# Softplus of the scan inputs, chunk by chunk under one activation table set

## The chip, the cores and the metric

One core of one Trainium2 chip. The metric is the device time of one execution in microseconds (us), the median of the runs shown. Before the change it is 799.05 us over 3 runs (798.55 to 800.51).

## What is computed

Two transformer-like layers over 2048 tokens of width 128, in fp32. Each layer is a normalised mixer followed by a normalised mixture of experts (8 experts, the best two for each token), both with gates and shifts from a small modulation product. The mixer of layer 0 is a selective scan, and the change lies mostly in what leads up to it:

```
u     = silu(conv(u) + conv_b)                  # 256 channels
delta = softplus(dt @ W_dt + b_dt)
h     = exp(delta*A) * h + (delta*u) * B        # step by step, 16 states for each channel
y     = sum over states of h * C
```

Before each of the four sublayers stands `_layernorm(x) = (x - mean) / sqrt(var + 1e-5)`, which is then scaled and shifted. The mixer of layer 1 is a kernelised (exponential-feature) attention.

## The kernel before, in words

Activations lie with the 128 channels on the partitions and the 2048 tokens along the free axis. The tokens are worked in 4 chunks (`NC`) of 512 (`CH`). The 256 inner channels are two halves (`HV = 2`), so `u`, `delta`, `rg` and `vmax` are tiles of 128 x 2 x 2048. The program is a row of blocks. In a block each engine has its own list of instructions, written out by hand, and semaphores order them across engines. An engine runs its list strictly in order, and between two blocks all engines meet.

**The norm** (`layernorm`, used as `a0` ahead of the scan inputs, `f0` ahead of the first experts, `a1` ahead of the attention). TensorE makes the means (L143), VectorE subtracts them (L158), ScalarE squares (L173), TensorE makes the variances (L150). ScalarE then takes four logarithms (L177), four exponentials with scale -0.5 (L182, this is 1/sqrt), VectorE multiplies (L163), and ScalarE scales and shifts into `h` (L187). Ahead of all this, a 1-element Ln at L170 is issued while ScalarE has nothing to do. The norm `f0` ends with the routing products of TensorE over `h` (L302), `a1` with work of VectorE on the attention weights (L1326 to L1331), and `a0` with the exponential of `A_log` (L803) and the modulation vectors of layer 1. The fourth norm, `f1`, lies inside the attention block (class `ChunkNorm`) and takes a chunk's Ln and Exp one right after the other (L236, L238).

**The scan inputs** (`scan_inputs`). For each chunk: the input product (L891), the convolution on VectorE (L986 to L994), Silu (L935), the products for dt, B and C (L876) and for delta (L882). Softplus is taken as max(v, 0) + ln(1 + exp(-|v|)): ScalarE writes |v| into `delta` (L919), VectorE max(v, 0) into `vmax` (L980). After the loop over the chunks, ScalarE goes over four pieces of 128 x 1024, a half of the channels by half of the tokens each, with Exp, and then over the four again with Ln (both L945). VectorE adds `vmax` to the pieces (L1007), and the product of u and delta is made for pieces 0 and 1 by GpSimd (L969) and for pieces 2 and 3 by VectorE (L1010).

**The scan** (`scan`) is the block behind it. ScalarE makes exp(delta*A) (L1120), TensorE spreads B over the partitions (L1076), VectorE makes the input term (L1174) and the scan itself (L1188), GpSimd multiplies by C (L1149), TensorE adds up (L1084).

ScalarE's functions come in table sets. Loads (ACT_TABLE_LOAD) are placed by the compiler ahead of a function that the current set lacks. One load is written by hand, L1419, which picks `natural_log_exp_and_others` ahead of the attention's features.

Of the kernel before, what the change touches and what calls it, by code (L numbers as in the profile page):

```python
# [11 lines left out]
ALU = mybir.AluOpType  # L12
ACT = mybir.ActivationFunctionType
# [4 lines left out]
T = 2048  # L18
CH = 512
NC = T // CH  # L20
# [3 lines left out]
HV = DI // P  # L24
# [16 lines left out]
def build(nc, a, out):  # L41
    top = ExitStack()
    with top:
        def sb(name, shape, dt=F32, on=top, **kw):
            return on.enter_context(nc.sbuf_tensor(name, shape, dt, **kw))
# [3 lines left out]
        def sem(name):  # L49
            live.append(nc.alloc_semaphore(name))  # L50
            return live[-1]
# [21 lines left out]
        ones = sb("ones", [P, P])  # L73
        ln_eps = sb("ln_eps", [P, 1])
        spare = sb("spare", [P, 1])
# [31 lines left out]
        def layernorm(tag, layer, shift_col, scale_col, loads=(), beside=None):  # L107
# [4 lines left out]
            with ctx:  # L112
                xc = sb(f"xc_{tag}", [P, T], on=ctx)
                sq = sb(f"sq_{tag}", [P, T], on=ctx)
                mean_ready = sem(f"mean_ready_{tag}")
                centred = sem(f"centred_{tag}")
                squared = sem(f"squared_{tag}")
                var_ready = sem(f"var_ready_{tag}")
                log_ready = sem(f"log_ready_{tag}")
                rstd_ready = sem(f"rstd_ready_{tag}")  # L120
                normed = sem(f"normed_{tag}")
                h_ready = sem(f"h_ready_{tag}")


                def also(key, *args):
                    if beside and key in beside:
                        beside[key](*args)

                block = ctx.enter_context(nc.Block())

                @block.sync
                def _(sp):
                    issue(sp, loads)
                    also("sp", sp)

                @block.gpsimd
                def _(pool):
                    also("pool", pool)

                @block.tensor  # L140
                def _(pe):
                    for c in range(NC):
                        pe.matmul(PS[:, c * CH:(c + 1) * CH], mean_w[:], x[:, c * CH:(c + 1) * CH],  # L143
                                  start=True, stop=True).then_inc(mean_ready, 1)
                    if beside and "pe_mid" in beside:
                        pe.wait_ge(centred, 2)
                        beside["pe_mid"](pe)
                    for c in range(NC):
                        pe.wait_ge(squared, c + 1)
                        pe.matmul(PS[:, (NC + c) * CH:(NC + c + 1) * CH], mean_w[:], sq[:, c * CH:(c + 1) * CH],  # L150
                                  start=True, stop=True).then_inc(var_ready, 1)
                    also("pe_end", pe, h_ready)

                @block.vector
                def _(dve):
                    for c in range(NC):
                        dve.wait_ge(mean_ready, c + 1)
                        dve.tensor_tensor(xc[:, c * CH:(c + 1) * CH], x[:, c * CH:(c + 1) * CH], PS[:, c * CH:(c + 1) * CH],  # L158
                                          ALU.subtract).then_inc(centred, 1)
                    also("dve_mid", dve)  # L160
                    for c in range(NC):
                        dve.wait_ge(rstd_ready, c + 1)
                        dve.tensor_tensor(xc[:, c * CH:(c + 1) * CH], xc[:, c * CH:(c + 1) * CH], sq[:, c * CH:(c + 1) * CH],  # L163
                                          ALU.mult).then_inc(normed, 1)
                    also("dve_end", dve)

                @block.scalar
                def _(act):

                    act.activation(spare[:], ones[:, 0:1], ACT.Ln)  # L170
                    for c in range(NC):
                        act.wait_ge(centred, c + 1)
                        act.activation(sq[:, c * CH:(c + 1) * CH], xc[:, c * CH:(c + 1) * CH],  # L173
                                       ACT.Square).then_inc(squared, 1)
                    for c in range(NC):
                        act.wait_ge(var_ready, c + 1)
                        act.activation(sq[:, c * CH:(c + 1) * CH], PS[:, (NC + c) * CH:(NC + c + 1) * CH], ACT.Ln,  # L177
                                       bias=ln_eps[:]).then_inc(log_ready, 1)
                    for c in range(NC + 2):
                        if c < NC:  # L180
                            act.wait_ge(log_ready, c + 1)
                            act.activation(sq[:, c * CH:(c + 1) * CH], sq[:, c * CH:(c + 1) * CH], ACT.Exp,  # L182
                                           scale=-0.5).then_inc(rstd_ready, 1)
                        if c >= 2:
                            act.wait_ge(normed, c - 1)
                            tok = slice((c - 2) * CH, (c - 1) * CH)
                            act.activation(h[:, tok], xc[:, tok], ACT.Identity,  # L187
                                           bias=mod[:, layer, shift_col:shift_col + 1],
                                           scale=mod[:, layer, scale_col:scale_col + 1]).then_inc(h_ready, 1)
                    also("act_end", act)  # L190
# [625 lines left out]
        u = sb("u", [P, HV, T], on=sc)  # L816
        rg = sb("rg", [P, HV, T], on=sc)
        delta = sb("delta", [P, HV, T], on=sc)
# [4 lines left out]
        def scan_inputs():  # L823
# [3 lines left out]
            with ctx:  # L827
# [20 lines left out]
                v_abs = sem("v_abs")  # L848
                v_max = sem("v_max")
                soft_exp = sem("soft_exp")  # L850
                soft_ln = sem("soft_ln")
                delta_ready = sem("delta_ready")
# [8 lines left out]
                        sp.dma_start(bc_dram[:, tok], bc[:, tok]).then_inc(bc_stored, 16)  # L861
                    sp.wait_ge(bc_stored, 16 * NC)

                pieces = [lambda v, j=j, t=t: v[:, j, t:t + T // 2] for j in range(HV) for t in (0, T // 2)]
                POOL_SHARE = 2

# [33 lines left out]
                def _(act):  # L902
# [35 lines left out]
                    with act.Fori(1, NC) as c:  # L938
                        chunk(c, True)
                    after(NC - 1)  # L940
                    for step, (func, kw) in enumerate(((ACT.Exp, dict(scale=-1.0)), (ACT.Ln, dict(bias=ones[:, 0:1])))):
                        for k, piece in enumerate(pieces):

                            act.wait_ge(*((v_abs, HV * NC) if step == 0 else (soft_exp, k + 1)))
                            act.activation(piece(delta), piece(delta), func,  # L945
                                           **kw).then_inc(soft_exp if step == 0 else soft_ln, 1)

                @block.gpsimd
                def _(pool):
                    pool.memset(ur[:, :, 0:KW - 1], 0.0).then_inc(pad_ready, 1)  # L950
                    pool.sem_inc(split_step, 4)

                    with pool.Fori(0, NC) as c:
                        tok = ds(c * CH, CH)
                        pool.wait_ge(bc_ready, 2 * c + 4)
                        pool.tensor_tensor(bc_rest[:], bc[:, tok], bc_split[0:2 * NS, tok],
                                           ALU.subtract).then_inc(split_step, 1)
                        pool.wait_ge(split_step, 4 * c + 5)
                        one = ones[0:2 * NS, 0:1].broadcast_to([2 * NS, CH])
                        pool.tensor_tensor(bc_mid[:], bc_rest[:], one, ALU.mult).then_inc(split_step, 1)  # L960
                        pool.tensor_tensor(bc_split[32:32 + 2 * NS, tok], bc_rest[:], one,
                                           ALU.mult).then_inc(split_step, 1)
                        pool.wait_ge(split_step, 4 * c + 7)
                        pool.tensor_tensor(bc_split[64:64 + 2 * NS, tok], bc_rest[:], bc_mid[:],
                                           ALU.subtract).then_inc(split_step, 1)
                        pool.wait_ge(split_step, 4 * c + 8)
                    for k, piece in enumerate(pieces[:POOL_SHARE]):
                        pool.wait_ge(delta_ready, k + 1)
                        pool.tensor_tensor(piece(u), piece(u), piece(delta), ALU.mult)  # L969

                @block.vector
                def _(dve):
# [32 lines left out]
                    for k, piece in enumerate(pieces):  # L1005
                        dve.wait_ge(soft_ln, k + 1)
                        dve.tensor_tensor(piece(delta), piece(delta), piece(vmax), ALU.add).then_inc(delta_ready, 1)  # L1007
                    for k, piece in list(enumerate(pieces))[POOL_SHARE:]:
                        dve.wait_ge(delta_ready, k + 1)
                        dve.tensor_tensor(piece(u), piece(u), piece(delta), ALU.mult)  # L1010

# [858 lines left out]
```

## Time and profile before

| | us |
|---|---|
| median of the runs | 799.05 |
| the profiled execution | 798.74 |
| its span on the core | 796.90 |
| norm a0 and the loads ahead of it | 0 to 26.1 |
| scan inputs, chunk loop | 26.1 to 63.8 |
| scan inputs, softplus and products of u and delta | 63.8 to 83.0 |
| scan | 83.0 to 302.0 |
| norm f0 | 302.0 to 321.0 |
| experts, layer 0 | 321.0 to 471.1 |
| norm a1 | 471.1 to 492.5 |
| attention with norm f1 | 492.5 to 659 |
| experts, layer 1 | 659 to 796.9 |

The span is the time from the first to the last instruction that the profiler saw, and 1.84 us of the execution lie outside it. PE is TensorE (PEld its weight loads), DVE VectorE, ACT ScalarE, POOL GpSimd, SP the engine that issues most transfers. The busy shares over the whole span are PE 70%, DVE 65%, POOL 55% and ACT 44%. They are averages over stages with different limits.

### The profile page before, as it was taken

How to read it: one execution, taken by the hardware profiler on the slowest of the kernel's cores; microseconds unless marked ns; L12 is line 12 of the kernel's file. 1: busy time of each engine (PE TensorE's matmuls, PEld its weight loads, DVE VectorE, ACT ScalarE, POOL GpSimd, SP SyncE). 2: the span in 40 equal slices, each digit the busy share in tenths (PEclk: the TensorE clock that was granted, in tenths of full speed). 3: DMA queues.
4: the chain of work that ended last, by engine and by line, in shares of the span. 5: the costliest groups of instructions: out<-in, count | busy, mean ns of one | idle time of the engine just before them, and what ended most of it. 6: DMA issues, size and time to landing. Idle time of an engine off the chain costs nothing. (4 is left out here: it accounts for less than half of the span.)

```text
span 796.9 us, 8281 instructions
## 1 busy us (share of the span) xinstructions
PE 561.2 (70%) x2238; PEld 347.8 (44%) x2238; DVE 519.4 (65%) x834; ACT 351.3 (44%) x595; POOL 438.9 (55%) x348
## 2 busy tenths in 40 slices
PE   6681477775777677459999664999597832877772
PEld 3230122222222224337777433888357721766661
DVE  3574999999999973833443254899949746333333
ACT  4776544343443426223333245688653531322332
POOL 2065599898997981037777402787300002477770
PEclk9895689999999998569999957999797975899995
DMA  4000545433345317701111232200000010111115
GB/s 122 4 7 3 117 108 114 97 106 105 100 105 111 98 48 217 211 23 51 51 54 49 63 79 88 71 0 0 0 1 0 14 41 20 30 54 51 50 49 166
DMA packets 43975, 53.40 MB, mean 67 GB/s; under 512 B 6304, under 2 KB 28896, under 8 KB 43552
## 3 DMA queue, kind: packets, MB, share of 16 engines
q1 hardware_dynamic: 38944, 42.70, 19.6%
q0 software_dynamic: 4992, 10.23, 4.3%
q8 instruction: 19, 0.31, 0.2%
q14 instruction: 20, 0.16, 0.1%
HBM read 44.39 MB, written 8.52 MB: 66 GB/s over the span
## 5 line engine op out<-in xcount | busy, mean ns | idle before, releaser
L1084 PE MATMUL PS<-prod,ident 128*128 128x512 f32 x256 | 135.1, 658 | 37.3 <-POOL prod L1149 32.9
L1149 POOL TENSOR_TENSOR prod<-st,cs 128x1024 f32<-128x1024 f32 x64 | 149.0, 2351 | 17.5 <-DVE st L1188 17.5
L1188 DVE TENSOR_TENSOR_SCAN st<-PS,st,db 128x512 f32<-128x512 f32 x128 | 156.0, 1275 | 0.0
L1120 ACT ACTIVATE PS<-delta,a_neg 128x512 f32<-128x512 f32 x128 | 88.1, 691 | 113.9 <-DVE st L1188 113.9
L539 POOL DMA_INDIRECT xb_f<-h_rows_f,src_f x78 | 75.5, 968 | 60.6 <-DVE src_f L636 37.5
L446 PE MATMUL PS<-expert_w,xt_f 128*128 x312 | 103.3, 456 | 0.1
L547 POOL DMA_INDIRECT y_rows_f<-ob_f,dest_f x78 | 76.9, 985 | 47.6 <-DVE ob_f L663 29.3
L1084 PEld LDWEIGHTS PS<-prod,ident 128*128 128x128 f32 x256 | 50.2, 206 | 98.3 <-POOL prod L1149 51.0
L504 ACT ACTIVATE sg_f<-PS 128x352 f32<-128x352 f32 (+1 forms) x78 | 33.1, 424 | 118.4 <-PE PS L446 118.4
L658 DVE TENSOR_TENSOR hid_f<-sg_f,PS 128x352 f32<-128x352 f32 (+1 forms) x78 | 36.8, 472 | 73.3 <-PE PS L446 52.7
L446 PEld LDWEIGHTS PS<-expert_w,xt_f 128*128 128x128 f32 x312 | 55.9, 199 | 16.3 <-issue 2.8
L1475 POOL TENSOR_TENSOR half<-sq 128x512 f32<-128x512 f32 x32 | 41.4, 1292 | 31.4 <-ACT sq L1438 30.3
L463 PE MATMUL PS<-expert_w,hidt_f 128*128 x390 | 57.1, 277 | 1.6 <-DVE ob_f L663 1.6
L439 PE MATMUL PS<-ident,xb_f 128*128 128x128 f32 x78 | 25.4, 325 | 41.8 <-DMA xb_f<-h_rows_f,src_f 24.4
L1174 DVE TENSOR_TENSOR db<-u,PS 128x1024 f32<-128x1024 f32 x44 | 53.1, 1206 | 1.3 <-PE PS L1076 1.3
L529 POOL MEMSET cum_f<- 128x1 f32 x2 | 0.2, 98 | 93.7 <-POOLq L1529 77.5
L463 PEld LDWEIGHTS PS<-expert_w,hidt_f 128*128 128x128 f32 x390 | 50.2, 193 | 2.3 <-issue 2.3
L1076 PE MATMUL PS<-bc_split,sel 96*128 96x512 bf16 x44 | 19.0, 432 | 45.0 <-DVE db L1174 24.7
L651 DVE COPY xt_f<-PS 128x128 f32<-128x128 f32 x78 | 22.5, 288 | 39.5 <-PE PS L439 39.2
L511 ACT ACTIVATE hidt_f<-PS 128x384 f32<-128x384 f32 (+1 forms) x78 | 34.1, 438 | 30.3 <-PE PS L454 30.3
L1137 POOL TENSOR_TENSOR db<-u,bb 128x1024 f32<-128x1024 f32 x20 | 47.2, 2358 | 0.0
L663 DVE COPY ob_f<-PS 128x128 f32<-128x128 f32 x78 | 22.8, 292 | 27.2 <-PE PS L463 27.2
(276 smaller groups left out, 1040.8 us busy)
## 6 DMA issues: line engine op xcount, KB each, us to landing
cs<-bc_rows SPq DMA_DIRECT2D x64, 256.0 KB, 3.5
bb<-bc_rows SPq DMA_DIRECT2D x20, 256.0 KB, 4.4
yb_f<-y_rows_f SPq DMA_DIRECT2D x16, 256.0 KB, 5.0
expert_w<-in_w SPq DMA_DIRECT2D x2, 1408.0 KB, 7.9
expert_w<-in_w SPq DMA_DIRECT2D x4, 512.0 KB, 9.4
h_rows_f<-rows_f SPq DMA_DIRECT2D x8, 256.0 KB, 2.3
expert_w<-in_w SPq DMA_DIRECT2D x2, 1024.0 KB, 5.9
xb_f<-h_rows_f,src_f POOLq DMA_INDIRECT x78, 2.5
```

The lines of the kernel that those rows point to most:

```text
L446: pe.matmul(bank(GU_BANK + b % RH * 2 + j)[:, 0:width], xt[:, b % RT, :], w[:, ds(expert[b], width)], start=True, stop=True).then_inc(done, 1)
L463: mm = pe.matmul(bank(OUT_BANK)[:, 0:P], hidt[:, b % RH, k * P:(k + 1) * P], w2[:, ds(expert[b] + k * P, P)], start=(k == 0), stop=(k == K ...
L539: pool.indirect_dma_start(xb[:, b % RX, :], None, h_rows, bass.IndirectOffsetOnAxis(ap=src[:, b:b + 1], axis=0)).then_inc(gathered[b % RX] ...
L547: pool.indirect_dma_start(y_rows, bass.IndirectOffsetOnAxis(ap=dest[:, b:b + 1], axis=0), ob[:, b, :], None).then_inc(scattered, 16)
L658: dve.tensor_tensor(hid[:, b % RH, 0:width], sg[:, b % RH, :], bank(GU_BANK + b % RH * 2 + 1)[:, 0:width], ALU.mult).then_inc(hid_ready, 1)
L1084: mm = pe.matmul(bank(Y_BANK + j), ident[:], prod[:, n % RP, j, :], start=(n == 0), stop=(n == NS - 1))
L1120: act.activation(bank(DA_BANK + (n % RA) * HV + j), delta[:, j, c * CH:(c + 1) * CH], ACT.Exp, scale=a_neg[:, j, n:n + 1]).then_inc(da_rea ...
L1137: pool.tensor_tensor(db[:, n % RB], u[:, :, c * CH:(c + 1) * CH], bb[:, g % RBB, :].unsqueeze(1).broadcast_to([P, HV, CH]), ALU.mult).then ...
L1149: pool.tensor_tensor(prod[:, n % RP], st[:, n], cs[:, n % RC, :].unsqueeze(1).broadcast_to([P, HV, CH]), ALU.mult).then_inc(prod_ready, 1)
L1174: dve.tensor_tensor(db[:, n % RB], u[:, :, c * CH:(c + 1) * CH], bank(B_BANK).unsqueeze(1).broadcast_to([P, HV, CH]), ALU.mult).then_inc(d ...
L1188: dve.tensor_tensor_scan(st[:, n, j, :], bank(DA_BANK + (n % RA) * HV + j), db[:, n % RB, j, :], initial=st[:, n, j, CH - 1:CH], op0=ALU.m ...
L1475: pool.tensor_tensor(half[:, s], sq[:, s, :, 0:DH // 2], sq[:, s, :, DH // 2:DH], ALU.add).then_inc(half_ready[s], 1)
```

## The change

It has two parts. In every `layernorm` the 1-element Ln gives way to a hand-written load of the set `natural_log_exp_and_others`. In `scan_inputs` the same set is loaded by hand ahead of softplus, the four pieces become the four chunks (both halves of the channels, 512 tokens), ScalarE does Exp and Ln of a chunk before it goes to the next, and VectorE adds `vmax` and makes the product with u for each chunk in turn. GpSimd makes no product of u and delta any more.

```diff
@@ layernorm, ScalarE
-                    act.activation(spare[:], ones[:, 0:1], ACT.Ln)
+                    act.preload_act_table_set("natural_log_exp_and_others")
@@ scan_inputs
-                pieces = [lambda v, j=j, t=t: v[:, j, t:t + T // 2] for j in range(HV) for t in (0, T // 2)]
-                POOL_SHARE = 2
+                pieces = [lambda v, c=c: v[:, :, c * CH:(c + 1) * CH] for c in range(NC)]
@@ scan_inputs, ScalarE
-                    for step, (func, kw) in enumerate(((ACT.Exp, dict(scale=-1.0)), (ACT.Ln, dict(bias=ones[:, 0:1])))):
-                        for k, piece in enumerate(pieces):
-
-                            act.wait_ge(*((v_abs, HV * NC) if step == 0 else (soft_exp, k + 1)))
-                            act.activation(piece(delta), piece(delta), func,
-                                           **kw).then_inc(soft_exp if step == 0 else soft_ln, 1)
+                    act.preload_act_table_set("natural_log_exp_and_others")
+                    act.wait_ge(v_abs, HV * NC)
+                    for k, piece in enumerate(pieces):
+                        act.activation(piece(delta), piece(delta), ACT.Exp, scale=-1.0).then_inc(soft_exp, 1)
+                        act.wait_ge(soft_exp, k + 1)
+                        act.activation(piece(delta), piece(delta), ACT.Ln, bias=ones[:, 0:1]).then_inc(soft_ln, 1)
@@ scan_inputs, GpSimd
-                    for k, piece in enumerate(pieces[:POOL_SHARE]):
-                        pool.wait_ge(delta_ready, k + 1)
-                        pool.tensor_tensor(piece(u), piece(u), piece(delta), ALU.mult)
@@ scan_inputs, VectorE
                     for k, piece in enumerate(pieces):
                         dve.wait_ge(soft_ln, k + 1)
                         dve.tensor_tensor(piece(delta), piece(delta), piece(vmax), ALU.add).then_inc(delta_ready, 1)
-                    for k, piece in list(enumerate(pieces))[POOL_SHARE:]:
                         dve.wait_ge(delta_ready, k + 1)
                         dve.tensor_tensor(piece(u), piece(u), piece(delta), ALU.mult)
```

## Rows read from the trace of the kernel before

**Rows 1.** Busy time of a stretch: length, PE, PEld, DVE, ACT, POOL, clock, DMA, GB/s.

```profile
63.80:83.00 19.20, 0.00 (x0) 0.00 (x0) 11.94 (x7) 10.72 (x10) 9.49 (x5) 0.50 0.00 0
```

**Rows 2.** Timeline of the softplus stretch: start, length, engine, line, idle before, releaser.

```profile
63.80 1.28 ACT L945 ACT_TABLE_LOAD   x1
...
65.09 3.89 ACT L945 ACTIVATE delta<-delta 128x1024 f32<-128x1024 f32 x4
...
70.30 4.27 ACT L945 ACTIVATE delta<-delta,ones 128x1024 f32<-128x1024 f32 x4
71.55 8.92 DVE L1007 TENSOR_TENSOR delta<-delta,vmax 128x1024 f32<-128x1024 f32 x4 [6.99 <-ACT delta L945]
72.86 6.54 POOL L969 TENSOR_TENSOR u<-u,delta 128x1024 f32<-128x1024 f32 x2 [5.85 <-DVE delta L1007]
80.40 2.35 DVE L1010 TENSOR_TENSOR u<-u,delta 128x1024 f32<-128x1024 f32 x2
```

**Rows 3.** Lengths in ns (least/median/most), first and last start: lines 945, 1007, 1010.

```profile
L945 ACT ACTIVATE delta<-delta x4: 1039/1040/1056, 65.1 to 67.9; 128x1024 f32<-128x1024 f32 x4
L945 ACT ACTIVATE delta<-delta,ones x4: 1133/1135/1147, 70.3 to 73.4; 128x1024 f32<-128x1024 f32 x4
...
L1007 DVE TENSOR_TENSOR delta<-delta,vmax x4: 1218/2290/3367, 71.5 to 77.1; 128x1024 f32<-128x1024 f32 x4
...
L1010 DVE TENSOR_TENSOR u<-u,delta x2: 1211/1212/1212, 80.4 to 81.5; 128x1024 f32<-128x1024 f32 x2
```

**Rows 4.** Timeline of the start of the scan.

```profile
83.01 1.28 ACT L1120 ACT_TABLE_LOAD   x1 [8.45 <-PEq L827]
...
84.05 1.22 DVE L1174 TENSOR_TENSOR db<-u,PS 128x1024 f32<-128x1024 f32 x1 [1.30 <-PE PS L1076]
84.31 3.13 ACT L1120 ACTIVATE PS<-delta,a_neg 128x512 f32<-128x512 f32 x5
...
85.30 1.28 DVE L1188 TENSOR_TENSOR_SCAN st<-PS,st,db 128x512 f32<-128x512 f32 x1
```

**Rows 5.** Timeline of ScalarE in norm a0.

```profile
17.56 0.69 ACT L177 ACTIVATE sq_a<-PS,ln_eps 128x512 f32<-128x512 f32 x1 [0.17 <-PE PS L150]
18.27 1.28 ACT L182 ACT_TABLE_LOAD   x1
19.56 1.67 ACT L182 ACTIVATE sq_a<-sq_a 128x512 f32<-128x512 f32 x3
```

**Rows 6.** Timeline of norm f0.

```profile
313.72 7.00 PE L302 MATMUL PS<-wg,h 128*128 128x8 f32 x32 [4.46 <-ACT h L187]
314.10 2.21 ACT L187 ACTIVATE h<-xc_f,mod 128x512 f32<-128x512 f32 x3
```

**Rows 7.** Table loads by line: busy us, ns of one, idle before, releaser.

```profile
L182 ACT ACT_TABLE_LOAD x3 | 3.8, 1283 | 0.1
...
L1419 ACT ACT_TABLE_LOAD x1 | 1.3, 1283 | 1.0 <-PEq L112 1.0
```

**Rows 8.** Timeline of ScalarE in the fourth norm, f1, inside the attention.

```profile
622.26 0.68 ACT L236 ACTIVATE sq_f<-PS,ln_eps 128x512 f32<-128x512 f32 x1
622.97 0.63 ACT L238 ACTIVATE sq_f<-sq_f 128x512 f32<-128x512 f32 x1
```

**Rows 9.** Timeline of VectorE where one instruction waits for the one before it.

```profile
36.40 0.75 DVE L994 SCALAR_TENSOR_TENSOR cv<-ur,conv_w,taps 128x512 f32<-128x512 f32 x1 [0.23 <-DVE taps L989]
...
321.34 0.29 DVE L573 TENSOR_REDUCE stat_f<-lg 128x16 f32<-128x128 f32 x1
321.67 0.29 DVE L574 TENSOR_TENSOR eq_f<-lg,stat_f 128x128 f32<-128x128 f32 x1
```

**Rows 10.** TensorE in norm f0 by stretches, and products of 64 columns at the upper clock.

```profile
312.00:312.40 0.40, 0.00 (x0) 0.00 (x0) 0.40 (x1) 0.40 (x2) 0.00 (x0) 1.00 1.15 348
...
312.80:313.20 0.40, 0.00 (x0) 0.00 (x0) 0.40 (x2) 0.40 (x2) 0.00 (x0) 0.50 1.18 309
...
477.26 1.89 PE L1305 MATMUL PS<-pt,wkt 128*128 128x64 f32 x16
```

## The prediction

> **What bounds the kernel now.** I read the page first, for the shares of busy time, and then the busy time by stretches, because the change lies in places that last 20 us each and an average over 797 us says nothing of them. In the stretch of softplus TensorE does nothing, and VectorE, ScalarE and GpSimd are each busy for about half of the time [rows 1]: no engine is full, so the stretch is a chain. The timeline shows its links [rows 2]. ScalarE loads a table, takes four Exp, loads another table (the gap from 68.98 to 70.30), takes four Ln. VectorE idles 6.99 us until the first Ln has landed, since all four Exp stand ahead of it. Then VectorE adds and GpSimd multiplies at the same time, and both are slow: the add takes 1218 ns where it runs alone and up to 3367 ns beside GpSimd, the median being 2290 [rows 3]. VectorE ends at 82.75 (80.40 and 2.35), and the scan's block starts at 83.01 [rows 2, 4].
>
> In the norms the chain is ScalarE's own at one point: the last Ln ends at 18.25, the load of the other set starts at 18.27, and the first Exp at 19.56 [rows 5]. The load stands there in each of the three norms, 1283 ns every time [rows 7], and in f0 TensorE waits 4.46 us for the result [rows 6].
>
> **Softplus, step by step.** The load at 63.80 stays where it is, now written by hand, and the first Exp still starts at 65.09. For one chunk ScalarE takes Exp 1.040, then the wait for its own result, then Ln 1.135 [rows 3]. Such a wait inside a straight list costs little: Ln starts at 622.26, lasts 0.68, and Exp, which waits for it, starts at 622.97, 0.03 later [rows 8]. The first Ln ends at 65.09 + 1.04 + 0.03 + 1.135 = 67.30. The next Exp waits for nothing, so it overlaps with the Ln by 0.09 (four Exp take 3.89, so their starts are (3.89 - 1.04)/3 = 0.95 apart) [rows 2, 3]. A chunk costs ScalarE 1.04 + 0.03 + 1.135 - 0.09 = 2.12 us.
>
> VectorE starts 0.115 after the first Ln, as it does now (71.55 against 70.30 + 1.135), at 67.41. GpSimd's earlier work, the split of B and C, ends at 67.0 (72.86 less its 5.85 of idle time) [rows 2], and after the change nothing of GpSimd lies beside VectorE, so I take the lengths of instructions that run alone: add 1.218, product 1.212 [rows 3]. The product waits for its own add: 0.03 by the straight list of the routing (321.34 + 0.29 to 321.67), 0.23 by the loop of the convolution [rows 9]. These are the two ends; I take 0.03, because this list is straight as well. The next add overlaps with the product by 0.07 (two products take 2.35 against 2 x 1.212). A chunk costs VectorE 1.218 + 0.03 + 1.212 - 0.07 = 2.39 us, more than ScalarE's 2.12, so VectorE is the bound from its first add. It ends at 67.41 + 4 x 2.39 + 0.07 = 77.04 in place of 82.75: **5.7 us saved**. The new wait on ScalarE has the remaining chunks queued behind it, and VectorE waits for them, but with 0.27 us of slack in each chunk. If waits cost 0.23 on VectorE, 0.8 us of this is lost; if the product could overlap its add fully, 0.4 would be gained. The pieces are strided over the two halves now, which costs nothing: the same shape over u in the scan takes 1.22 [rows 4].
>
> **The scan's first load.** With the joint set current, the load at 83.01 should go. It is worth nothing. The first scan starts at 85.30, and what lands last ahead of it is VectorE's own input term, 84.05 + 1.22 = 85.27; the first exp(delta*A) was there at 84.31 + 0.69 = 85.00 [rows 4]. That term waits for TensorE's spread of B (the releaser in its row), which no table touches. The transfers of B and C in the scan keep their place at the start of the block. Where the input term were faster, the load would be next, with 0.3 us between them.
>
> **The norms.** The load at L170 stays as a load, in time that ScalarE idles; the 1-element Ln behind it goes, and with it nothing of the path. The load ahead of L182 goes. The Exp then follows the last Ln with the overlap of 0.09, at 18.16 in place of 19.56: 1.40 us. Behind it stand VectorE's product, ScalarE's scaling and, in f0, TensorE's routing products, in a1 VectorE's work on the weights, in a0 the exponential of A; each of them waits for this chain and moves as a whole. Three norms give 3 x 1.40 = **4.2 us**. The lower end is the bare load, 3 x 1.28 = 3.8. L1419 keeps its load, at the start of a block, where ScalarE has nothing to do until the attention's first products are made.
>
> The Trainium skill (ScalarE: Activation LUTs, What ACT_TABLE_LOAD costs) puts a drain of about 1.38 us beside each load, 2.66 us for a switch. The norms would then give 8.0 and the whole 785.0. The trace has no room for it: from the end of Ln to the start of Exp pass 1.31 us, load included [rows 5], so I give that way no chance of its own.
>
> **The sum.** 5.7 + 4.2 + 0 = 9.9 us. The profiled execution took 798.74 us, of which 796.90 are its span; less 9.9 it is **788.8 us**. The median of the runs is 0.3 above that execution, well inside their spread of 2 us.
>
> **Rivals.** *The clock holds in norm f0* (a faster end of the same change). TensorE's clock was still granted at 1.00 (2.4 GHz) at 312.0 and at 0.50 (1.2 GHz) from 312.8, TensorE being idle since 309.26 (313.72 less 4.46); the routing products began at 313.72 and ran at the lower level, 7.00 us for 32 [rows 6, 10]. After the change they begin 1.4 us sooner, at about 312.3, before that fall. At the upper level 16 products of 64 columns took 1.89 us, 0.12 each [rows 10]. The last h lands at 316.31 now; at 0.12 each, the eight products that wait for it would end 1.0 later, at 317.3, and not at 320.72. This end is 3.4 us sooner, over and above the 1.4, and the time would be 785.4. Against it: in the whole of those 7 us the clock did not rise, so these small products may not hold it either. The Trainium skill (TensorE: Matmul & The Clock Gate, What's actually happening) says that the throttled state is the default and activity releases it, which fits. Some part of this gain is likely, the whole is not. Chance 0.14.
>
> *The norms give nothing*: something else becomes late, for instance transfers of the norm's weights. For: VectorE and TensorE idle only by the chain of ScalarE here, so it would have to be a thing that the timeline doesn't show. Time 798.74 - 5.7 = 793.0. Chance 0.05.
>
> *The loads multiply* (slower). If a set is not seen as joint where the load is written by hand, each change from Exp to Ln reloads. In softplus a chunk then costs ScalarE 1.28 + 1.04 + 1.28 + 1.135 + 0.03 = 4.77, the last Ln ends at 63.80 + 4 x 4.77 = 82.9, and the last add and product at 85.5: 2.7 later than now; the norms keep their loads. 801.4 us. It decides from the sixth load in softplus on (63.80 + 4 x 2.2 + 6 x 1.28 + 2.5 for the last add and product is 82.8). Against it: behind the hand-written L1419 Ln and Exp follow each other in f1 with no load between [rows 8], though L1419 loads once [rows 7]. Chance 0.03. That only some of the loads go, so that the change half does what it says, leaves about no difference: 0.02.
>
> **How the numbers follow.** The forecast has 0.76. Its own ends are 0.4 down and 0.8 + 0.4 up, and the runs of one kernel lie up to 1.5 above their median. With most of the clock's case taken in at the low side, the range is 786.0 to 791.2. A measurement of this kernel can tell about 0.3% (2.4 us) from no change. The forecast, the clock and the idle norms are all faster by more than that, 0.95; same 0.02; slower 0.03.
>
> **What would show it.** In the new profile: one load at L945's place and none at L182 and L1120; the first add near 67.4 less the 1.4 of a0; adds and products of 1.22 each with no longer one among them; softplus over 13.2 us after the last |v|; each norm 1.4 us shorter. A product of VectorE over 1.3 us, an idle time of VectorE between chunks, or a load between Exp and Ln would show a step wrong. A total that differs by more than 2 us while these stretches agree would lie in the clock, in the routing products first.

## The result, and the profile after

The changed kernel takes 785.71 us (median of 6 runs, 783.98 to 790.98), the kernel before in the same comparison 798.8 us. The ratio is 0.9852, 95% interval 0.9822 to 0.9881, which is 9.5 to 14.2 us on 798.8. The sum of the prediction, 9.9 us, lies in this interval near its small end; the median itself is 0.3 us below the predicted range. With the six runs of after_again, below, the changed kernel has twelve, and their median is 787.2, inside the range. The profiled execution took 788.17 us, 10.6 less than that of before, and its span 786.40 in place of 796.90. The lines below carry the new numbers: from L864 on they are one to five less than before.

The timeline of the changed kernel in the softplus stretch, beside [rows 2]:

```profile
62.49 1.28 ACT L940 ACT_TABLE_LOAD   x1
...
63.78 1.06 ACT L943 ACTIVATE delta<-delta 128x1024 f32<-128x1024 f32 x1
64.55 1.15 POOL L963 TENSOR_TENSOR bc_split<-bc_rest,bc_mid 32x512 f32 x1 [0.17 <-POOL bc_split L960]
64.87 1.15 ACT L945 ACTIVATE delta<-delta,ones 128x1024 f32<-128x1024 f32 x1
65.93 1.04 ACT L943 ACTIVATE delta<-delta 128x1024 f32<-128x1024 f32 x1
66.12 1.23 DVE L1003 TENSOR_TENSOR delta<-delta,vmax 128x1024 f32<-128x1024 f32 x1 [2.87 <-ACT delta L945]
67.00 1.15 ACT L945 ACTIVATE delta<-delta,ones 128x1024 f32<-128x1024 f32 x1
67.38 1.22 DVE L1005 TENSOR_TENSOR u<-u,delta 128x1024 f32<-128x1024 f32 x1
...
68.53 1.22 DVE L1003 TENSOR_TENSOR delta<-delta,vmax 128x1024 f32<-128x1024 f32 x1
...
69.78 1.23 DVE L1005 TENSOR_TENSOR u<-u,delta 128x1024 f32<-128x1024 f32 x1
...
70.92 1.22 DVE L1003 TENSOR_TENSOR delta<-delta,vmax 128x1024 f32<-128x1024 f32 x1
...
72.17 1.23 DVE L1005 TENSOR_TENSOR u<-u,delta 128x1024 f32<-128x1024 f32 x1
73.31 1.22 DVE L1003 TENSOR_TENSOR delta<-delta,vmax 128x1024 f32<-128x1024 f32 x1
74.57 1.23 DVE L1005 TENSOR_TENSOR u<-u,delta 128x1024 f32<-128x1024 f32 x1
76.05 0.34 SPq L1058 DMA_DIRECT2D cs<-bc_rows  x1
```

One load stands here, the first add begins 3.63 us behind its start (predicted 67.41 - 63.80 = 3.61), a chunk costs VectorE 2.39 to 2.41 (66.12 to 68.53 is the longest) and it ends at 75.80, 13.31 behind the load (predicted 13.24, before 18.95). No instruction of VectorE is slow, and it never idles between chunks. GpSimd's split of B and C ends at 65.70, 0.4 us ahead of the first add; this matters in an experiment below.

The same kernel in norm a0 (beside [rows 5]) and at the start of the scan (beside [rows 4]):

```profile
17.16 0.69 ACT L177 ACTIVATE sq_a<-PS,ln_eps 128x512 f32<-128x512 f32 x1 [0.17 <-PE PS L150]
17.74 1.66 ACT L182 ACTIVATE sq_a<-sq_a 128x512 f32<-128x512 f32 x3
...
76.08 2.52 ACT L1115 ACTIVATE PS<-delta,a_neg 128x512 f32<-128x512 f32 x4 [3.67 <-PEq L827]
...
77.10 1.22 DVE L1169 TENSOR_TENSOR db<-u,PS 128x1024 f32<-128x1024 f32 x1 [1.30 <-PE PS L1071]
...
78.35 1.28 DVE L1183 TENSOR_TENSOR_SCAN st<-PS,st,db 128x512 f32<-128x512 f32 x1
```

From the start of the last Ln to the first Exp pass 0.58 us in place of 2.00: 1.42 saved. From the scan's first instruction to its first scan step pass 2.30 us (76.05 to 78.35) in place of 2.29: the load that is gone there gave nothing.

Stretches of one profiled execution each, in us, taken from the timelines as the time from the first instruction of a block to the first of the next (softplus from the start of the last |v|, so it holds 0.7 more than when counted from the table load):

| | a0 | chunk loop | softplus | scan | f0 | experts 0 | a1 | features | rest of attention | experts 1 | span |
|---|---|---|---|---|---|---|---|---|---|---|---|
| before | 17.5 | 37.0 | 19.9 | 219.1 | 18.9 | 150.1 | 21.6 | 78.3 | 78.5 | 147.4 | 796.9 |
| before_again | 17.9 | 37.4 | 19.9 | 219.1 | 18.9 | 150.0 | 21.7 | 78.2 | 78.7 | 147.0 | 797.5 |
| changed | 15.8 | 37.5 | 14.3 | 219.1 | 17.4 | 151.1 | 20.1 | 76.9 | 78.0 | 147.6 | 786.4 |
| after_again | 15.8 | 37.5 | 14.3 | 219.2 | 17.4 | 149.7 | 19.1 | 78.1 | 79.0 | 147.9 | 786.7 |
| norms_only | 16.1 | 37.5 | 19.9 | 219.2 | 16.9 | 150.5 | 19.7 | 77.0 | 77.7 | 147.1 | 790.2 |
| table_only | 16.8 | 39.3 | 18.5 | 219.2 | 16.7 | 149.4 | 20.5 | 77.5 | 78.0 | 147.2 | 791.7 |
| softplus_only | 18.2 | 37.5 | 14.3 | 219.1 | 17.4 | 146.4 | 21.9 | 78.0 | 79.0 | 148.0 | 788.5 |
| pool_share | 16.6 | 39.3 | 16.2 | 219.1 | 17.2 | 149.6 | 19.6 | 77.0 | 77.7 | 146.4 | 787.3 |
| exp_first | 17.1 | 36.7 | 17.0 | 219.2 | 17.4 | 150.0 | 20.4 | 77.1 | 78.1 | 147.7 | 789.5 |
| scan_load | 15.9 | 37.5 | 14.3 | 219.1 | 17.4 | 147.2 | 20.4 | 77.1 | 78.4 | 146.9 | 783.2 |
| f0_warm | 16.8 | 39.3 | 14.3 | 219.2 | 15.9 | 150.9 | 20.6 | 77.2 | 78.1 | 146.9 | 787.9 |
| load_early | 17.1 | 36.7 | 13.7 | 219.1 | 17.4 | 150.1 | 20.3 | 77.0 | 78.0 | 148.3 | 786.5 |
| chunk0_early | 16.6 | 40.1 | 10.5 | 219.1 | 16.4 | 148.5 | 19.6 | 76.7 | 77.9 | 146.3 | 780.5 |
| warm_all | 15.9 | 37.6 | 10.5 | 219.1 | 14.8 | 149.3 | 19.1 | 75.2 | 78.5 | 146.2 | 774.9 |

Read it by columns. The scan never moves. Softplus repeats to 0.1 us wherever its code is the same. The chunk loop takes 36.7 to 39.3 with unchanged code, and the first expert block 146.4 to 151.1. These two, and norms and features with a clock that changes within them, are where the profiles of one code differ. The loop's length goes with TensorE's granted clock over its last chunk: 36.7 where the clock stayed at 1.00 (exp_first, load_early), 37.0 to 37.5 where it fell to 0.50 and was back before the last products, and 39.3 where it fell at 57.7 to 58.3 and stayed low to the loop's end (table_only, pool_share, f0_warm).

### The profile page after: what moved, and what is told of

It reads as the page before. It is cut to its first block and busy times, and to the rows that moved or that the text cites. A ratio compares the mean times of both kernels' runs of the same rounds, so it can differ in the third digit from the quotient of the medians.

```text
span 786.4 us, 8273 instructions
## 1 busy us (share of the span) xinstructions
PE 554.9 (71%) x2238; PEld 344.7 (44%) x2238; DVE 518.1 (66%) x836; ACT 344.4 (44%) x587; POOL 432.9 (55%) x346
## 5 line engine op out<-in xcount | busy, mean ns | idle before, releaser
L539 POOL DMA_INDIRECT xb_f<-h_rows_f,src_f x78 | 75.8, 971 | 60.5 <-DVE src_f L636 37.4
L547 POOL DMA_INDIRECT y_rows_f<-ob_f,dest_f x78 | 77.1, 988 | 47.8 <-DVE ob_f L663 29.5
L446 PEld LDWEIGHTS PS<-expert_w,xt_f 128*128 128x128 f32 x312 | 55.6, 199 | 14.2 <-issue 1.2
L439 PE MATMUL PS<-ident,xb_f 128*128 128x128 f32 x78 | 25.4, 325 | 45.0 <-DMA xb_f<-h_rows_f,src_f 27.7
```

The source lines that it names most:

```text
L446: pe.matmul(bank(GU_BANK + b % RH * 2 + j)[:, 0:width], xt[:, b % RT, :], w[:, ds(expert[b], width)], start=True, stop=True).then_inc(done, 1)
L539: pool.indirect_dma_start(xb[:, b % RX, :], None, h_rows, bass.IndirectOffsetOnAxis(ap=src[:, b:b + 1], axis=0)).then_inc(gathered[b % RX] ...
L547: pool.indirect_dma_start(y_rows, bass.IndirectOffsetOnAxis(ap=dest[:, b:b + 1], axis=0), ob[:, b, :], None).then_inc(scattered, 16)
```

## The experiments

**The change without its softplus part.**

```diff
 # kernel before, layernorm only
-                    act.activation(spare[:], ones[:, 0:1], ACT.Ln)
+                    act.preload_act_table_set("natural_log_exp_and_others")
```

> Only the norms' part: the joint set is loaded by hand, softplus stays as before. My sum: each of norms a0, f0 and a1 is 1.4 us shorter, no load at L182, the softplus stretch stays at 19.2, so 4.2 us faster than before. Rival, every switch of set costs load and drain (2.66 us): 8.0 us faster. Rival, the 3 us by which the measured median beat my sum come from the norms: about 7 us faster. The scan keeps no load at L1120 only if its set is seen as joint; before it Ln stands under its own set, so I expect that load still there, at no cost.

792.76 us (10 runs), ratio 0.994 (0.992 to 0.996): 3.2 to 6.4 us. The norms are 1.4, 2.0 and 1.9 us shorter in its profile, softplus has its two loads and takes 19.9 in the table. The 8.0 of load and drain is outside the interval, and so is 7. The sum's 4.2 stands. The load at the scan's start is still there, as expected, and the scan takes 219.2.

**The joint set in softplus, and nothing else of that part.**

```diff
 # norms_only, scan_inputs, ScalarE
+                    act.preload_act_table_set("natural_log_exp_and_others")
                     for step, (func, kw) in enumerate(((ACT.Exp, ...
```

> The norms' part, and in softplus the joint set alone: old order (four Exp, then four Ln), old pieces, GpSimd keeps its two products. My theory: the second load in softplus goes, the first Ln follows the last Exp with 0.09 of overlap, and everything behind moves 1.4 us, so the stretch takes 17.8 us and the whole is 5.6 us faster than before. Rival, the load was hidden because VectorE's contended adds set the end: stretch still 19.2, 4.2 us faster.

792.23 us, ratio 0.9914 (0.9889 to 0.9938), 4.9 to 8.9 us. The 5.6 lies in the interval and 4.2 (a ratio of 0.9947) just outside it, which is thin evidence; the timeline settles it. Table loads of this kernel, by its own line numbers, and its chain:

```profile
65.53 1.28 ACT L941 ACT_TABLE_LOAD   x1
...
66.83 3.89 ACT L946 ACTIVATE delta<-delta 128x1024 f32<-128x1024 f32 x4
70.63 4.25 ACT L946 ACTIVATE delta<-delta,ones 128x1024 f32<-128x1024 f32 x4
71.86 8.93 DVE L1008 TENSOR_TENSOR delta<-delta,vmax 128x1024 f32<-128x1024 f32 x4 [5.56 <-ACT delta L946]
...
83.33 0.35 POOL L1130 MEMSET st<- 128x2 f32 x9 [3.62 <-POOLq L827]
```

65.53 to 83.33 is 17.80, as expected, against 19.21. The contended adds still take 8.93: of the 5.65 us that the part gains, the table is 1.4 and the other 4.2 lie in order and engines.

**The change without the norms' part.** The changed kernel with the 1-element Ln back in `layernorm`.

> Only the softplus part, the norms keep the 1-element Ln and their second load at L182. My sum: stretch of softplus 13.6 us in place of 19.2, nothing else, 5.7 us faster than before. If parts add up, this and the norms' part together give the 9.9 us of the sum, or more by the same excess as the whole change showed; if the excess lies in either part, that one shows it alone.

790.28 us (7 runs), ratio 0.9912 (0.9881 to 0.9943), about 7.0 us. The expectation left something out, and the list of loads shows it:

```profile
L170 ACT ACT_TABLE_LOAD x2 | 2.6, 1283 | 10.0 <-PEq L742 5.9 <-PEq L1262 4.2
L182 ACT ACT_TABLE_LOAD x2 | 2.6, 1283 | 0.0
```

Two of each, not three: norm f0 has neither. The set that softplus loads by hand is still current behind the scan, and it has Ln as well as Exp, so the compiler places nothing in f0. The softplus part alone brings 5.65 + 1.5, which fits the 7.0; in the whole change this 1.5 is counted once, under the norms. a0 and a1 keep their loads (18.2 and 21.9).

**GpSimd's share back.**

```diff
 # changed kernel
+                    for k in range(2):                      # GpSimd
+                        pool.wait_ge(delta_ready, k + 1)
+                        pool.tensor_tensor(pieces[k](u), pieces[k](u), pieces[k](delta), ALU.mult)
 # VectorE makes the product for k >= 2 only
```

> The changed kernel, but GpSimd makes the products of chunks 0 and 1 again and VectorE those of chunks 2 and 3. My theory, GpSimd and VectorE slow each other: adds beside a GpSimd product take 3.3 us in place of 1.22 and the product on GpSimd 3.3, so the stretch takes about 15.5 us in place of 13.6, 8 us faster than before. Rival, the two engines run side by side without loss: VectorE has two products less, ScalarE becomes the bound, and the stretch takes about 13 us or less, 0.5 us shorter than in the changed kernel.

789.2 us, ratio 0.9905 (0.9873 to 0.9936), 5.1 to 10.1 us. The timeline of that kernel, VectorE and GpSimd:

```profile
70.21 2.35 POOL L969 TENSOR_TENSOR u<-u,delta 128x1024 f32<-128x1024 f32 x1 [3.53 <-DVE delta L1007]
...
70.96 3.81 DVE L1007 TENSOR_TENSOR delta<-delta,vmax 128x1024 f32<-128x1024 f32 x2 [0.83 <-ACT delta L945]
...
73.72 3.26 POOL L969 TENSOR_TENSOR u<-u,delta 128x1024 f32<-128x1024 f32 x1 [1.16 <-DVE delta L1007]
...
74.81 3.25 DVE L1010 TENSOR_TENSOR u<-u,delta 128x1024 f32<-128x1024 f32 x1
77.98 1.21 DVE L1007 TENSOR_TENSOR delta<-delta,vmax 128x1024 f32<-128x1024 f32 x1
```

Beside GpSimd's second product VectorE's takes 3.25 us and ends at 78.06, 1.08 behind the end of GpSimd's (76.98); the next add, alone, takes 1.21. From the load at 65.27 to the scan at 80.72 pass 15.45, the 15.5 expected and 1.9 more than without GpSimd's help. Two engines lose here against one.

**All Exp first, under one set.**

```diff
 # changed kernel, ScalarE
                     for k, piece in enumerate(pieces):
                         act.activation(piece(delta), piece(delta), ACT.Exp, scale=-1.0).then_inc(soft_exp, 1)
+                    for k, piece in enumerate(pieces):
                         act.wait_ge(soft_exp, k + 1)
```

> The changed kernel, but ScalarE takes all four Exp ahead of the four Ln, under the one set; VectorE still adds and multiplies chunk by chunk and GpSimd makes no product. My theory: the first Ln ends 3 x 0.95 - 0.12, about 2.7 us, later (at 5.2 us behind the load instead of 2.2), VectorE stays the bound behind it with 2.39 a chunk, so the stretch takes 16.3 us in place of 13.6. Rival, the order is worth nothing because VectorE catches up: 13.6.

788.86 us, ratio 0.9886 (0.9862 to 0.991). The timeline of that kernel:

```profile
63.42 1.28 ACT L940 ACT_TABLE_LOAD   x1
...
68.51 4.25 ACT L946 ACTIVATE delta<-delta,ones 128x1024 f32<-128x1024 f32 x4
69.75 1.23 DVE L1004 TENSOR_TENSOR delta<-delta,vmax 128x1024 f32<-128x1024 f32 x1 [5.56 <-ACT delta L946]
```

The first add begins 6.33 us behind the load in place of 3.63, and the softplus column reads 17.0 in place of 14.3: 2.7 longer both times, as expected. With the 1.4 of the table and the 1.9 of GpSimd's share the parts are 6.0 where the whole is 5.65: nearly additive.

**A load at the scan's start.** One more `preload_act_table_set` ahead of ScalarE's loop in the scan of the changed kernel.

> The changed kernel with one more load of the same set by hand at the start of ScalarE's list in the scan, where the kernel before had its load. My theory: no cost, since VectorE's input term ends later than load and first exponential together; from the scan's start to the first scan instruction pass 2.3 us as before, the scan takes 219.1 us. Rival, the load's removal is where the excess of the change came from: scan 1.3 us longer or more.

785.32 us, ratio 0.9858 (0.983 to 0.9886); the scan takes 219.1. The timeline shows the load hidden:

```profile
76.61 1.28 ACT L1110 ACT_TABLE_LOAD   x1 [3.66 <-PEq L827]
...
77.65 1.22 DVE L1170 TENSOR_TENSOR db<-u,PS 128x1024 f32<-128x1024 f32 x1 [1.30 <-PE PS L1071]
77.91 3.13 ACT L1116 ACTIVATE PS<-delta,a_neg 128x512 f32<-128x512 f32 x5
78.90 1.28 DVE L1184 TENSOR_TENSOR_SCAN st<-PS,st,db 128x512 f32<-128x512 f32 x1
```

76.61 to 78.90 is 2.29, load or not.

**TensorE kept busy in norm f0.** An idle product is one whose result nobody reads.

```diff
 # changed kernel, layernorm, TensorE, behind the variances, for f0
+                        pe.wait_ge(centred, NC)
+                        for _ in range(3):
+                            pe.matmul(PS[:, (NC - 1) * CH:NC * CH], mean_w[:], x[:, 0:CH], start=True, stop=True)
```

> The changed kernel; in norm f0 TensorE makes three idle products (mean_w by x, 128 x 512, into a bank that nobody reads any more) behind the variances, 2.6 us of the 3.04 us in which it waits for the first h. Theory, the clock case of my prediction: the clock is at 1.00 when the routing products begin, they take 0.12 us each and norm f0 becomes up to 3.4 us shorter (17.5 to about 14). Rival: products of 8 columns don't hold the clock, it falls within them, and only a part is gained, 1 to 2.5 us. If the clock has nothing to do with it: 17.5 and no gain.

786.98 us, ratio 0.986 (0.9829 to 0.9892): no difference that the time can tell. The stretch is 15.9 in one profile, in place of 16.4 to 17.4 in the ten profiles that have neither load nor idle products in f0. Timeline of TensorE, and its stretches behind (the clock is the third number from the end):

```profile
305.27 2.74 PE L155 MATMUL PS<-x,mean_w 128*128 128x512 f32 x6
308.47 1.06 PE L306 MATMUL PS<-wg,h 128*128 128x8 f32 x8 [0.46 <-ACT h L191]
309.70 4.25 PE L306 MATMUL PS<-wg,h 128*128 128x8 f32 x24 [0.17 <-ACT h L191]
```

```profile
308.00:309.00 1.00, 0.54 (x6) 0.53 (x5) 0.63 (x3) 1.00 (x3) 0.00 (x0) 1.00 1.14 346
309.00:310.00 1.00, 0.83 (x8) 0.74 (x7) 0.66 (x1) 1.00 (x2) 0.00 (x0) 1.00 1.17 295
310.00:311.00 1.00, 1.00 (x10) 1.00 (x10) 0.00 (x0) 1.00 (x2) 0.00 (x0) 0.94 1.16 290
```

The first eight routing products take 1.06 us, 0.13 each, at the upper level (2.4 GHz). Then the clock falls at about 310.9 although TensorE has been busy without a gap since 309.70: here products of 8 columns didn't hold it. The rival of the expectation is right.

**The load ahead of the last chunk.** `preload_act_table_set` moved from behind `after(NC - 1)` to ahead of it.

> The changed kernel with the load of the joint set ahead of the last chunk's dt, B, C and |v| (Copy and Abs), where ScalarE idles 3.08 us. Theory: the load is hidden, the softplus stretch after the last |v| takes 12.3 us in place of 13.6, 1.3 us faster than the changed kernel, which is about 11 us below the kernel before by the sum. Rival, Copy and Abs are not in the joint set, so a load is placed again: 13.6 and no gain.

786.97 us, ratio 0.9847 (0.9817 to 0.9876); the stretch is 13.7 in place of 14.3, so 0.6 gained and not 1.3. No load is placed again, so the rival is wrong too. The load did leave the stretch; what takes back 0.7 of its 1.28 is GpSimd:

```profile
65.17 1.15 POOL L963 TENSOR_TENSOR bc_split<-bc_rest,bc_mid 32x512 f32 x1 [0.18 <-POOL bc_split L960]
...
65.46 1.93 DVE L1003 TENSOR_TENSOR delta<-delta,vmax 128x1024 f32<-128x1024 f32 x1 [1.59 <-ACT delta L945]
```

The first add now begins while GpSimd still splits B and C, and takes 1.93 in place of 1.23. The 0.4 us of distance that the changed kernel has there is gone.

**Softplus of chunk 0 ahead of the last chunk.**

```diff
 # changed kernel, abridged, ScalarE (softplus(k): wait for v_abs of chunk k, Exp, wait, Ln)
+                    act.preload_act_table_set("natural_log_exp_and_others")
+                    softplus(0)
                     after(NC - 1)
+                    for k in range(1, NC):
+                        softplus(k)
 # VectorE likewise: softplus(0) (add, product), after(NC - 1), softplus(1) to softplus(3)
```

> The changed kernel; the table load and the softplus of chunk 0 (Exp, Ln, add, product) stand ahead of the last chunk's dt, B, C and |v|, where ScalarE idles 3.08 us and VectorE 5.25 us; chunks 1 to 3 follow as before. Theory: the load (1.28) and one VectorE chunk (2.39) leave the stretch, the load and the two functions (3.4 us) stand 0.4 us over ScalarE's idle time, so the scan starts about 3.3 us sooner. Rival, ScalarE becomes the bound since its three chunks now end as late as VectorE's: the gain is the load alone, 1.3 us, or less.

782.98 us (6 runs), ratio 0.9827 (0.9787 to 0.9867). The stretch behind the last |v| is 10.5 in place of 14.3, 3.8 less; a part comes back in the loop, which holds the work now: it took 40.1, against 39.3 in the profiles whose clock fell in the last chunk as it did here, so about 3.0 are left of the 3.3 expected. Against the changed kernel the time is 2.0 to 2.5 us lower by the ratios (0.9852 and 0.9858), with intervals that overlap, so the time alone does not show it.

**All three gaps filled.** chunk0_early with idle products in each norm: 5 behind a0's modulation products, 3 in f0, 7 in a1.

> The kernel with softplus of chunk 0 ahead of the last chunk, and idle products of TensorE (mean_w by x, 128 x 512, read by nobody) in the gaps of all three norms: 5 behind a0, 3 in f0, 7 in a1. Theory: the clock stays at 1.00 over the gap, so the first products of the chunk loop, the routing products and the first products of the features run at the upper level: loop about 1 us shorter, f0 1.5 as it was with idle products there alone, features 1 to 1.5. About 3.5 us faster than chunk0_early, 17 below the kernel before by the stretches. Rival: the clock falls within the stretches anyway and what one gains is given back by the next fall; no difference to chunk0_early beyond f0's 1.5.

779.18 us (6 runs, 776.7 to 784.09), ratio 0.9767 (0.9735 to 0.9799) in the same comparison in which the changed kernel has 0.9858 (0.9829 to 0.9886): 7.3 us lower, clear of the intervals. Part of this is chunk0_early's; against that kernel the intervals overlap, and its profile's span is 5.6 us longer. f0 takes 14.8, the features 75.2, and the chunk loop, with chunk 0's softplus in it, 37.6. The first products of the features in the changed kernel, then in this one:

```profile
486.29 0.63 PE L64 MATMUL PS<-wk_low,hs_high 128*128 128x512 f32 x1
486.72 0.63 PE L65 MATMUL PS<-wk_high,hs_low 128*128 128x512 f32 x1
```

```profile
477.15 0.40 PE L64 MATMUL PS<-wk_low,hs_high 128*128 128x512 f32 x1
477.38 0.39 PE L65 MATMUL PS<-wk_high,hs_low 128*128 128x512 f32 x1
```

They follow each other at 0.43 us there and 0.23 here: the upper level of the clock, from the first product on.

**Both kernels again.**

> The changed kernel once more, with more rounds. The medians of six runs each said 13.1 us, my sum says 9.9. If the sum is right and the rest is spread from run to run, this gives a ratio nearer 0.988 (9.5 us) and another profile in which the four stretches of my sum last as before (norm a0, softplus, f0, a1) and the difference to the other profile lies in the chunk loop and the expert blocks. If the 3 us are real, the ratio stays at 0.985 or below.

> The kernel before against itself. It gives a second profile of it, and shows what the comparison calls a difference where there is none. My theory: the four stretches of the sum last as in the first profile (a0 17.5, softplus 19.2 behind the last |v|, f0 18.9, a1 21.5), the scan 219.1, and chunk loop and expert blocks differ by 1 to 4 us from one profile to the next; ratio 1.000 within its interval. If a stretch of the sum is 1 us or more longer here than in the first profile, the excess over my sum lies there: the first profile was then a lucky one for that stretch.

after_again: 788.1 us (6 runs), ratio 0.9858, interval 9.1 to 13.7 us. before_again: ratio 1.0004 (0.9981 to 1.0027), its runs from 796.2 to 800.75, and the runs of the kernel before beside them from 794.5 to 804.66. The stretches of the sum repeat within 0.4 us in before_again. The two profiled executions of the changed kernel (788.2, 788.5) lie 10.3 to 11.1 below those of before (798.7, 799.3).

## Why the prediction was right, and where it was off

**The softplus steps** held to 0.1 us each: first Ln, wait inside a straight list 0.03, VectorE as the bound at 2.39 a chunk, its end, 5.65 us in place of 5.7. That GpSimd's help is a loss in the new order is shown by pool_share, that the order is worth 2.7 by exp_first, the table 1.4 by table_only.

**The norms' step** held too: 1.42 between Ln and Exp, f0 1.5 shorter in both profiles, three norms 4.2 by the sum and 4.8 by norms_only. The Trainium skill (ScalarE: Activation LUTs, What ACT_TABLE_LOAD costs) puts a drain of about 1.38 us beside each load, by which this part would have been 8.0, an estimate. Trace and runs do not agree with it: from the end of Ln to the start of Exp passed 1.31 us with the load in it, and norms_only has 3.2 to 6.4.

**The scan's load**: worth nothing, as costed, shown by scan_load.

**The clock case** was given 0.14 as one event of up to 3.4 us. It is a matter of degree. In three of the ten profiles in which f0 has no load and no idle products (norms_only, table_only, chunk0_early) the first eight routing products ran at the upper level, and f0 was 0.5 to 1.0 us shorter than in the changed kernel; in pool_share the clock fell 0.3 us behind the first of them, and f0 was 0.2 shorter; in the other six the clock fell before their start. The row of norms_only:

```profile
311.38 1.06 PE L302 MATMUL PS<-wg,h 128*128 128x8 f32 x8 [3.04 <-ACT h L187]
312.60 5.29 PE L302 MATMUL PS<-wg,h 128*128 128x8 f32 x24 [0.17 <-ACT h L187]
```

"After the change they begin 1.4 us sooner, at about 312.3, before that fall" was therefore too sure: in the changed kernel the clock fell 0.2 us before the first routing product and in norms_only 1.2 behind it, with the same code in the norm.

**The step that failed** is the one on the spread: "well inside their spread of 2 us" and "up to 1.5 above their median" read three runs as if they showed it. All runs of the kernel before go from 793.4 to 804.7, of the changed one from 783.98 to 790.98. With a spread of 7 us a median of six can fall 0.3 us below the range by chance, and that of twelve is inside.

**A term that the sum left out** lies behind norm a1. Norm a1 and the features together took 99.9 us in all three profiles without the norms' part (before, before_again, softplus_only) and 96.3 to 98.0 in the ten that have it and no idle products in a1: 2.7 less in the mean, where the sum has 1.4. The rest goes with TensorE's clock, which is at 0.50 when the features begin. These are six microseconds from their first product on, in the kernel before and in the changed one (the clock is the third number from the end):

```profile
494.50:500.50 6.00, 5.98 (x15) 4.69 (x16) 0.45 (x1) 1.42 (x2) 1.28 (x1) 0.52 1.01 383
```

```profile
485.70:491.70 6.00, 6.00 (x19) 4.80 (x20) 0.46 (x1) 1.89 (x2) 1.29 (x1) 0.69 1.01 387
```

TensorE is as busy in both and gets 19 products done in place of 15. In nine of the ten profiles the clock was back at 1.00 3.2 to 4.2 us behind the first product, in after_again and the three without the norms' part 5.8 to 6.2. The prediction named the routing products as the first place of such a difference; it stands here. Why the clock comes back sooner was not tried, and one profile of each kernel doesn't show that it always does.

**What stays open**: both comparisons put the gain at 11 to 12 us, the sum says 9.9, and 9.9 is inside both intervals. Whether 1 to 2 us are real beyond the sum isn't settled by the time; by the profiles 1.3 of it lie in norm a1 and the features. One place where the kernel's own time moves without its code is the first expert block, where TensorE's wait for gathered rows differs from profile to profile. For the changed kernel, softplus_only and the kernel before, in this order (idle of TensorE and of its weight loads ahead of L439, by releaser):

```profile
  DMA xb_f<-h_rows_f,src_f: 14.7, 15
```

```profile
  DMA xb_f<-h_rows_f,src_f: 2.4, 11
```

```profile
  DMA xb_f<-h_rows_f,src_f: 7.2, 13
```

The block took 151.1, 146.4 and 150.1 us. The wait does not settle the length alone: after_again waited 13.9 us there, and its block took 149.7. What makes the gathers late in one execution and not in another was not tried.

## What to carry to other kernels

Where a stretch is a chain with three engines half busy, cost it link by link from lengths of instructions that run alone, and look for two engines that slow each other: the one that helps may be the loss (3.3 us in place of 1.2). A table set that has both functions saves each switch on the path and nothing off it, and it outlives its block, so look at who runs behind. A difference of under 1% in a kernel whose runs spread by 1% is told by the stretches, not by the medians.

## What the runs showed of the hardware that was not expected

Products of 8 columns did not hold TensorE's clock at 1.00 (it fell 2.4 us behind the first of them in f0_warm, in the middle of 24 without a gap), and 32 in a row, 7.0 us, did not raise it in the kernel before. With idle products of 512 columns in the gap it was still at 1.00 when the work behind the gap began, and they cost nothing on the path: f0 took 15.9 in f0_warm and 14.8 in warm_all, 16.4 to 17.4 without them. With the gaps of a0 and a1 filled too, warm_all stands 4.8 us below chunk0_early (ratios 0.9767 and 0.9827, each against the kernel before in its own comparison, and the ends of the intervals overlap by 0.1%). An add of VectorE is slowed by GpSimd's small work as well: 1.93 in place of 1.23 us beside a GpSimd instruction of 32 partitions. There and in pool_share VectorE's instruction ended 1.07 and 1.08 us behind the end of GpSimd's, so it looks like taking turns: nearly its whole length of 1.2 comes after GpSimd is done.
